# Latent values and turned latent probabilities of the second cross attention padded with zero rows to 128 partitions

### Which function is being tuned?

```python
    kv = jnp.concatenate([context, latents], axis=1)      # 512 + 32 rows in each of 8 batches
    q = rms_norm((latents @ Wq) per head of 128, q_norm_w)      # 32 heads
    k = rms_norm((kv @ Wk) per head of 128, k_norm_w)           # 8 KV heads
    v = (kv @ Wv) per head of 128                               # 8 KV heads
    scores = jnp.einsum('bhgqd,bhkd->bhgqk', qg, k) * scale
    probs = jax.nn.softmax(scores.astype(jnp.float32), axis=-1).astype(q.dtype)
    out = jnp.einsum('bhgqk,bhkd->bhgqd', probs, v)
    ...
    return out @ Wo
```

### Which lines change?

`vlat` and `pTlat` get 128 partitions instead of 32. GpSimd sets both wholly to zero at the start of the stage; the load of `vlat` and the copy into `pTlat` still write partitions 0 to 31 alone, and the product in `weigh`, whose text is unchanged, now runs over 128 rows, 96 of which are zero. The first load of `vlat` waits for the first of the two settings to zero, and VectorE waits for both before its first instruction of the stage.

```diff
@@ stage_context
         if with_latents:
             klat = sb(f"{tag}_klat", [P, 2, KVH, Q])
-            vlat = sb(f"{tag}_vlat", [Q, 2, KVH * HD])
-            pTlat = sb(f"{tag}_pTlat", [Q, 2, P])
+            vlat = sb(f"{tag}_vlat", [P, 2, KVH * HD])
+            pTlat = sb(f"{tag}_pTlat", [P, 2, P])
...
-        m_in = sem(f"{tag}_m_in")
+        m_in, zeros = sem(f"{tag}_m_in"), sem(f"{tag}_zeros")
@@ load_queries
                     sp.dma_start(klat[:, par], klat_dram[b]).then_inc(q_in[par], 16)
-                    sp.dma_start(vlat[:, par], vlat_dram[b]).then_inc(q_in[par], 16)
+                    if isinstance(pair, int) and pair == par == 0:
+                        sp.wait_ge(zeros, 1)
+                    sp.dma_start(vlat[0:Q, par], vlat_dram[b]).then_inc(q_in[par], 16)
@@ probs
                 if with_latents:
-                    dve.tensor_copy(pTlat[:, slot, :], op[0:Q, P:2 * P] if lat is None else lat)
+                    dve.tensor_copy(pTlat[0:Q, slot, :], op[0:Q, P:2 * P] if lat is None else lat)
@@ vector
             if with_mask:
                 dve.wait_ge(m_in, 16 * GRP)
+            if with_latents:
+                dve.wait_ge(zeros, 2)
             over_batches(dve, run)
@@ gpsimd
+            if with_latents:
+                pool.memset(vlat[:], 0.0).then_inc(zeros, 1)
+                pool.memset(pTlat[:], 0.0).then_inc(zeros, 1)
             over_batches(pool, run)
```

### What did one profiled run look like?

One profiled execution on the slowest core, in us unless ns is written; L12 is line 12 of the kernel. 1 busy time (PEld: TensorE's weight loads), 2 busy tenths in 40 slices (PEclk: granted clock), 3 DMA queues, 4 the chain that ended last, 5 costly groups with the idle time before them and its releaser, 6 DMA issues. The chain is left out here.

```text
span 1767.8 us, 23594 instructions
## 1 busy us (share of the span) xinstructions
PE 1588.8 (90%) x8286; PEld 1319.9 (75%) x8286; DVE 940.9 (53%) x1648; ACT 731.5 (41%) x1419; POOL 602.1 (34%) x576
## 2 busy tenths in 40 slices
PE   7899999999999697789999999999999998754778
PEld 5678888888888476677778888788878876643557
DVE  7525555555555656448324444444444465647972
ACT  6434444444444343437333333333333434334532
POOL 2234443443344200013224333343333330216951
PEclk9999999999999897789999999999999998856788
DMA  8400110110120263528321102022021207341002
GB/s 291 143 31 18 42 42 14 42 42 12 42 89 0 69 199 126 191 82 292 112 69 37 55 25 68 22 72 57 22 68 42 75 13 242 115 181 65 18 7 76
DMA packets 99950, 141.71 MB, mean 80 GB/s; under 512 B 20512, under 2 KB 64704, under 8 KB 95760
## 3 DMA queue, kind: packets, MB, share of 16 engines
q1 hardware_dynamic: 99856, 140.43, 24.7%
HBM read 118.88 MB, written 29.88 MB: 84 GB/s over the span
## 5 line engine op out<-in xcount | busy, mean ns | idle before, releaser
L67 PE MATMUL x_c_kp<-x_w_hi,x_ct_hi 128*128 128x512 f32 x512 | 210.6, 411 | 9.3 <-POOL x_ct_lo L761 5.9
L67 PE MATMUL x_c_vp<-x_w_hi,x_ct_hi 128*128 128x512 f32 x512 | 211.7, 414 | 2.0 <-ACT x_c_vv L618 2.0
L767 POOL TENSOR_TENSOR x_c_krr<-x_c_kms,minus_half 128x4 f32<-128x4 f32 x128 | 128.9, 1007 | 227.3 <-DVE x_c_kms L676 227.3
L69 PE MATMUL x_c_kp<-x_w_hi,x_ct_lo 128*128 128x512 f32 x512 | 201.7, 394 | 0.0
L68 PE MATMUL x_c_kp<-x_w_lo,x_ct_hi 128*128 128x512 f32 x512 | 201.1, 393 | 0.0
L618 ACT ACTIVATE x_c_vv<-x_c_vp 128x512 f32<-128x512 f32 x128 | 76.6, 598 | 300.4 <-PE x_c_vp L69 300.4
L69 PE MATMUL x_c_vp<-x_w_hi,x_ct_lo 128*128 128x512 f32 x512 | 200.4, 391 | 0.0
L68 PE MATMUL x_c_vp<-x_w_lo,x_ct_hi 128*128 128x512 f32 x512 | 200.2, 391 | 0.0
L761 POOL TENSOR_TENSOR x_ct_lo<-x_ct_raw,x_ct_hi 128x512 fp32r<-128x512 f32 x62 | 79.5, 1282 | 311.5 <-ACT x_ct_hi L604 311.5
L609 ACT ACTIVATE x_c_ksq<-x_c_kp 128x512 f32<-128x512 f32 x128 | 76.6, 599 | 211.0 <-PE x_c_kp L69 211.0
L772 POOL TENSOR_TENSOR x_c_k_lo<-x_c_kT,x_c_k_hi 128x512 fp32r<-128x512 f32 x114 | 146.9, 1288 | 0.0
(11 more groups left out here) (305 smaller groups left out, 3542.0 us busy)
## 6 DMA issues: line engine op xcount, KB each, us to landing
x_ct_raw<-ctxT SPq DMA_DIRECT2D x64, 256.0 KB, 2.8
x_o_raw<-wo SPq DMA_DIRECT2D x64, 256.0 KB, 6.0
x_q_raw<-wq SPq DMA_DIRECT2D x14, 1024.0 KB, 7.3
x_q_raw<-wkv SPq DMA_DIRECT2D x8, 1024.0 KB, 8.0
q_scratch<-x_ocur SPq DMA_DIRECT2D x32, 256.0 KB, 2.6
x_c_qcur<-q_scratch SPq DMA_DIRECT2D x16, 512.0 KB, 4.3
o_scratch<-x_ocur SPq DMA_DIRECT2D x16, 512.0 KB, 3.0
x_o_oraw<-o_scratch SPq DMA_DIRECT2D x32, 256.0 KB, 3.5
```

The lines of the kernel that those rows point to most:

```text
L67: pe.matmul(out, a_hi, b_hi, start=first, stop=False)
L69: return pe.matmul(out, a_lo, b_hi, start=False, stop=last)
L767: pool.tensor_tensor(krr[:, j, :], kms[:, j, :], c.minus_half[:, 0:GRP], ALU.pow).then_inc(krr_done, 1)
```

### How fast was the old version?

| | us |
|---|---|
| median of 3 runs | 1762.92 (1761.78 to 1763.5) |
| the profiled execution, its own time | 1769.59 |
| span of its profile | 1767.8 |
| TensorE (PE) busy | 1588.8 (90%) |
| weight loads (PEld) busy | 1319.9 (75%) |
| VectorE (DVE) busy | 940.9 (53%) |
| ScalarE (ACT) busy | 731.5 (41%) |
| GpSimd (POOL) busy | 602.1 (34%) |

### Did it help?

The edit saved 1.2% of the run time.

The changed kernel takes 1744.17 us (median of 5 runs, 1739.72 to 1748.23), against 1763.5 us of the kernel before timed beside it (1761.78 to 1766.7). The ratio is 0.988, 95% interval 0.9863 to 0.9896: between 18 and 24 us are gained. The profiled execution took 1745.53 us.

What follows compares the result with a forecast made beforehand. The prediction took TensorE to bound the loop of the second cross attention. From 1762.9 us it took 24 for the loop and 1.5 for the tail, and added 1 for the settings to zero: 1738 us, range 1732 to 1747.

Steps and rivals of the forecast that it cites:

- TensorE sets the pace in this loop: Loop of the second cross attention: TensorE's largest group waited only 1.3 us in 224 instances, so savings there count in full.
- The latent product costs 0.39 us more than its two instructions should: Second cross attention, each head: two 32-row instructions cost 0.59 us, not 0.20; 0.39 us put down to switching rows.
- The other way: Rival: the 0.39 us belongs to the changeover from context to latent operands; nothing saved, 1768 us; slower given 0.03.
- 56 heads at 0.39 to 0.45 us: Heads in the loop of the second cross attention, outside the tail: claimed to give 22 to 25 us.
- The tail: Last eight of 64 heads: the chain through VectorE and ScalarE is near and may keep the gain; 0 to 3 us.
- The settings to zero: Start of the stage, GpSimd: two fills, 2048 and 256 elements per partition, at most 5.8 us, 0 to 2 showing.
- The sum: Whole kernel: 1738 us, range 1732 to 1747; 0.91 given to faster by over 0.2%.

### Why was the prediction right, and where its sizes were off?

The main cause: a product of 32 rows between products of 128 rows made TensorE stall, and with the tiles padded to 128 rows it doesn't. For each head that was 0.39 us by the starts of the products (0.10 us on the way in, 0.27 on the way out, 0.02 in the first product behind), 0.385 us by the period of the loop, and the 56 heads in the loop give 56 x 0.385 = 21.6 us. With the padded, zeroed tiles kept and only 32 rows of them read, the kernel took 1764.79 us against 1766.09 before the change, and with 128 rows 1744.17 against 1763.5 and, once more, 1742.19 against 1764.33.

- TensorE sets the pace in this loop, so what its instructions save is gained in full. Right. The period of two heads fell from 17.85 to 17.08 us, that is by 0.77 us, and the timelines show 0.39 us at each of the two latent products.
- The latent product costs 0.39 us more than its two instructions should, and the reason is the change between 128 and 32 rows. Right in mechanism and size. Where the latent product was made twice for each head, the second one cost 0.22 us with 32 rows and 0.22 us with 128, so the rows themselves are free. The prediction had 0.20 us for such a full-row product; a part of its 0.39 us is thus normal cost, and the 0.02 us that the projection behind gained as well, which it didn't count, makes up for most of that. With 64 rows the kernel took 1763.92 us, no gain; with 96 rows 1741.82 us, all of it. The weight loads show what is lost. Before the change the load for the latent product started at 1099.42 and the product at 1099.43, the load for the projection behind it at 1099.84 and that product at 1099.84 too. After it each load is ahead of its product and runs under the one before:

The timeline after the change, weight loads (PEld) and products (PE) together:

```profile
1107.97 0.30 PEld L857 LDWEIGHTS x_c_op<-x_c_pTlat,x_c_vlat 128*128 128x128 f32 x2
1108.08 0.39 PE L857 MATMUL x_c_op<-x_c_pTlat,x_c_vlat 128*128 128x128 f32 x2
1108.19 0.19 PEld L67 LDWEIGHTS x_c_vp<-x_w_hi,x_ct_hi 128*128 128x128 f32 x1
1108.22 0.48 PE L67 MATMUL x_c_vp<-x_w_hi,x_ct_hi 128*128 128x512 f32 x1
```

The Trainium skill, page "TensorEngine Tiling (Array Packing)", section "Key Properties", says "Changing tiling mode (not just tile) drains the TensorE", and its section "Available Configurations" has 128, 64 and 32 rows and no 96. The runs agree on rows: 32 and 64 stall, 96 goes like 128. That the stall is this drain is argued from the page and not shown: the trace shows late weight loads and no tiling mode.

- The other way, that the 0.39 us belonged to the changeover from context to latent operands. It fell: those operands still follow each other, and the time is gone.
- 56 heads at 0.39 to 0.45 us, 22 to 25 us, of which I took 24. A little too much: the measured 0.385 us give 21.6. The upper end had no row behind it in the prediction.
- The tail, eight heads without projections, 0 to 3 us, of which I took 1.5. Somewhat too much. A head there took 1445.34 - 1442.29 = 3.05 us and takes 1421.66 - 1418.74 = 2.92: a third of the 0.39 arrives, 0.13 us. From the last latent product of the loop to that of the tail it took 1460.06 - 1433.86 = 26.20 us and takes 1435.72 - 1410.34 = 25.38, so 0.8 us came back in all. The rest of the 0.39 turned into a wait. The timeline of the tail after the change, and then before it:

```profile
1419.63 0.39 PE L857 MATMUL x_c_op<-x_c_pTlat,x_c_vlat 128*128 128x128 f32 x2
1419.77 0.19 ACT L625 ACTIVATION_READ_ACCUMULATOR x_c_pr<-x_c_scp,x_c_nmax 128x1 f32 x1
...
1420.01 0.30 PEld L833 LDWEIGHTS x_c_scp<-x_c_kT,x_c_qcur 128*128 128x128 f32 x2 [0.18 <-ACT x_c_pr L625]
1420.01 1.13 PE L833 MATMUL x_c_scp<-x_c_kT,x_c_qcur 128*128 128x512 f32 x2
```

```profile
1443.28 0.48 PE L850 MATMUL x_c_op<-x_c_pTlat,x_c_vlat 32*128 32x128 f32 x2
1443.32 0.19 ACT L623 ACTIVATION_READ_ACCUMULATOR x_c_pr<-x_c_scp,x_c_nmax 128x1 f32 x1
...
1443.69 1.13 PE L826 MATMUL x_c_scp<-x_c_kT,x_c_qcur 128*128 128x512 f32 x2
```

Before, ScalarE was done with the exponentials at 1443.51, and TensorE came to the next scores only at 1443.69. Now it waits for ScalarE, which is done at 1419.96, and starts at 1420.01.

- The settings to zero, at most 5.8 us of GpSimd of which 0 to 2 show. Too much: they are 1.81 and 0.31 us long, and none of it shows. The timeline of the start of the stage after the change:

```profile
874.35 1.81 POOL L797 MEMSET x_c_vlat<- 128x2048 f32 x1 [11.33 <-POOLq L242]
...
876.10 0.31 POOL L798 MEMSET x_c_pTlat<- 128x256 f32 x1
...
878.11 0.69 DVE L675 TENSOR_REDUCE x_c_kss<-x_c_ksq 128x4 f32<-128x512 f32 x1 [14.37 <-ACT x_c_ksq L611]
```

VectorE's first instruction waits for ScalarE's squares and not for the zeros, which were ready 1.7 us earlier (876.10 + 0.31 against 878.11). With the settings to zero and 32 rows read, the kernel was no slower than before, 1764.79 against 1766.09 us. My bound took a subtraction as the measure of a plain fill, which goes much faster: 2048 elements in 1.81 us against 512 in 1.28.

- The sum, 1738 us with a range of 1732 to 1747. The time is 1744.17 and 1742.19 us in two sets of runs: inside, in the upper half. The timelines give a gain of 21.6 us in the loop and 0.8 in the tail, 22.4 together; two traces whose loops turn with the same waits, one with 32 and one with 128 rows read from the padded tiles, give 519.5 - 497.1 = 22.4 us as well. The two sets of runs give 19.3 and 22.1. Single runs of the changed kernel spread over 7 to 9 us, so a difference of 3 us between these accounts can't be placed. Against the 22.4 us the forecast gain of 24.5 took the loop 2.4 us and the tail 0.7 us too high and the settings to zero 1 us too dear, which offsets a part.

### What carries over to other kernels?

A narrow product among full ones is priced by its neighbours: subtract the starts of the product before it and of the one behind it, and compare with a place that has none, for the mean duration showed a quarter of what it cost. Where TensorE sets the pace, pad a contraction of 32 or 64 rows with zero rows to 96 or 128 if the neighbours have 128, or put the narrow products next to each other, since a second one behind the first cost no more than a full one. Where a chain through other engines is just behind TensorE, as in the tail here, only the slack up to that chain comes back.

### What did the runs show of the hardware that was not expected?

A step between 128 and 32 columns did not stall as the one in rows did. The timeline of TensorE before the change, at the turning of the latent probabilities:

```profile
1111.39 0.39 PE L69 MATMUL x_c_kp<-x_w_hi,x_ct_lo 128*128 128x512 f32 x1
1111.62 0.27 PE L838 MATMUL x_c_op<-ident,x_c_pr 128*32 128x128 f32 x1
1111.73 0.60 PE L840 MATMUL x_c_ptp<-ident,x_c_pr 128*128 128x128 f32 x4
```

The product with 32 columns of weights started 0.23 us after the one before it, the usual distance, and the next one 0.11 us after that. The Trainium skill, page "TensorEngine Tiling (Array Packing)", section "Available Configurations", lists 128x32 as a configuration of its own, so by the rule on switching modes this product might have drained the array too. The trace shows nothing of the kind, and whether it ran in another mode the trace doesn't tell.

At a turn of the hardware loop TensorE stood still in either of two ways, and the choice changed between executions. Two traces of the changed kernel, from different executions, show both at the same turn:

```profile
1269.81 0.79 PE L67 MATMUL x_c_scp<-x_c_k_hi,x_c_q_hi 128*128 128x512 f32 x1 [2.46 <-issue]
```

```profile
1270.22 0.49 PE L67 MATMUL x_c_kp<-x_w_hi,x_ct_hi 128*128 128x512 f32 x1 [1.29 <-POOL x_ct_lo L765]
```

In the trace of before it waited 2.12 us for nothing that the profile shows, and then ran at a lower clock:

```profile
1286.95 0.51 PE L67 MATMUL x_c_scp<-x_c_k_hi,x_c_q_hi 128*128 128x512 f32 x1 [2.12 <-issue]
```

```profile
1288.00:1292.00 4.00, 4.00 (x14) 3.20 (x14) 1.39 (x3) 1.32 (x3) 1.14 (x1) 0.66 0.00 0
1292.00:1296.00 4.00, 4.00 (x23) 3.28 (x22) 1.05 (x3) 1.31 (x3) 1.08 (x2) 1.00 0.28 102
```

(The last two lines are the view by windows of that trace: window, length, busy time of TensorE, weight loads, VectorE, ScalarE and GpSimd, then the granted clock, the DMA share and GB/s.) The granted clock was 0.66 of 2.4 GHz from 1288 to 1292 us, a mean of stretches at 1.2 and at 2.4 GHz, and 14 products went through instead of 23. The length of the wait doesn't settle it: in the same trace a wait of 2.22 us at the turn before (up to 1141.76 us) was followed by a granted clock of 1.00. In the trace with 32 rows of the padded tiles read, TensorE waited at the same turn 1.29 us for the low half of a context chunk, and the clock stayed at 1.00.

These two traces differ by 523.0 - 519.5 = 3.5 us in the stretch with the same products in it; the first has two of the unexplained waits and the second none. The two traces of the changed kernel, with one such wait and with none, differ by 499.9 - 497.1 = 2.8 us in that stretch. So these turns can account for a part of the spread of single runs; what decides between the two ways stays open.
